# Attention and layer stages in one block: first tile projected in the last attention pass, weight splits spread over the first layer step, LayerNorm affine on ScalarE

**Profiler page.** How to read it: one execution, slowest core, us unless ns; L and a number is a source line. 1 busy time by engine, 2 the same in 40 slices (tenths; PEclk the granted TensorE clock), 3 DMA queues, 4 the chain that set the end, 5 groups by cost and what they waited for, 6 DMA issues and landing times.

```text
span 1464.4 us, 24262 instructions
## 1 busy us (share of the span) xinstructions
PE 1397.7 (95%) x7828; PEld 1066.0 (73%) x7828; DVE 961.4 (66%) x2664; ACT 853.1 (58%) x2175; POOL 754.2 (52%) x514
## 2 busy tenths in 40 slices
PE   5999978999999999999999999999999999999987
PEld 5778766677777777777776767777777777777766
DVE  5767657666666666667576767676766666666666
ACT  3555555564646465656566574747474747565763
POOL 2333336383837373737474643747373738383810
PEclk9999989999999999999999999999999999999998
DMA  7111020000000000000001010000000000000037
GB/s 213 30 57 52 20 68 1 1 1 1 0 0 0 0 0 0 0 0 0 0 1 46 14 59 1 1 0 0 0 0 0 0 0 0 0 0 0 0 106 238
DMA packets 35239, 33.28 MB, mean 23 GB/s; under 512 B 8364, under 2 KB 32896, under 8 KB 35200
## 3 DMA queue, kind: packets, MB, share of 16 engines
q1 hardware_dynamic: 35200, 32.79, 7.0%
HBM read 24.39 MB, written 8.39 MB: 22 GB/s over the span
## 4 chain that ended last, share of the span: by engine, by line
PE 72%; ACT 6%; issue 3%; DVE 1%; POOL 1%; DMA 1%; ACTq 0%; SPq 0%; DVEq 0%; POOLq 0%
PE l_psF L1271 9%; PE l_ring L1245 9%; PE l_psP L1245 9%; PE l_ring L1271 7%; PE l_ring L1340 7%; PE l_psP L1324 7%; PE l_psF L1358 6%; PE l_psS L1281 5%; ACT l_att L943 4%; PE l_psS L1293 4%; PE l_psF L1310 4%; PE l_ring L1281 2%; PE l_psS L1310 2%; PE l_psF L1252 1%; PE l_psF L1256 1%
## 5 line engine op out<-in xcount | busy, mean ns | idle before, releaser
L812 POOL TENSOR_TENSOR l_att<-l_att 128x1024 f32<-128x1024 f32 x64 | 154.1, 2408 | 322.6 <-DVE l_att L1054 322.6
L859 POOL TENSOR_TENSOR l_att<-l_att,l_rinv 128x1024 f32<-128x1024 f32 x64 | 121.2, 1894 | 66.9 <-DVE l_rinv L1111 66.0
L923 ACT ACTIVATE l_att<-l_psP 128x384 f32<-128x384 f32 (+1 forms) x128 | 70.2, 548 | 130.5 <-PE l_psP L1324 130.5
L828 POOL TENSOR_TENSOR l_u_lo<-l_att,l_u_hi 128x512 fp32r<-128x512 f32 x90 | 115.4, 1291 | 58.2 <-ACT l_u_hi L918 58.2
L1116 DVE COPY l_att<-l_psP 128x384 f32<-128x384 f32 (+1 forms) x128 | 78.8, 616 | 85.5 <-PE l_psP L1324 85.2
L1324 PE MATMUL l_psP<-ident,l_att 128*128 128x128 f32 x896 | 125.2, 280 | 2.2 <-DVE l_att L1116 1.5
L1324 PEld LDWEIGHTS l_psP<-ident,l_att 128*128 128x128 f32 x896 | 99.2, 142 | 32.1 <-issue 30.0
L819 POOL TENSOR_TENSOR l_att<-l_att,l_rn 128x1024 f32<-128x1024 f32 x64 | 121.6, 1913 | 0.0
L943 ACT ACTIVATE l_att<-l_psF,l_nb 128x256 f32<-128x256 f32 x256 | 117.8, 483 | 0.0
L1104 DVE CUSTOM_DVE_ANT_0 l_psF<-l_psF,w_mask 128x256 f32<-128x256 f32 x256 | 101.0, 455 | 24.2 <-issue 24.2
L1340 PE MATMUL l_ring<-l_att 128*64 128x256 f32 (+1 forms) x1024 | 111.5, 360 | 1.4 <-ACT l_att L923 1.4
(11 more groups left out here) (203 smaller groups left out, 4064.3 us busy)
## 6 DMA issues: line engine op xcount, KB each, us to landing
a_tables<-in_x SPq DMA_DIRECT2D x8, 512.0 KB, 4.2
scratch_s<-a_o SPq DMA_DIRECT2D x8, 512.0 KB, 3.0
l_att<-in_x SPq DMA_DIRECT2D x8, 512.0 KB, 8.7
l_att<-scratch_s SPq DMA_DIRECT2D x8, 512.0 KB, 9.7
out_dram<-l_att SPq DMA_DIRECT2D x7, 512.0 KB, 6.3
aw_stage<-in_wqkv SPq DMA_DIRECT2D x2, 768.0 KB, 7.5
l_att<-in_wqkv SPq DMA_DIRECT2D x2, 768.0 KB, 5.2
w_w_raw<-in_w SPq DMA_DIRECT2D x2, 640.0 KB
```

Of the source, the lines that this page charges most:

```text
L812: pool.tensor_tensor(rot[:, t, :], rot[:, t, :], t2[t % 2], ALU.add).then_inc(S["added"], 1)
L828: pool.tensor_tensor(U_lo[0:rows, j, :], gate_of(j, attn)[0:rows, :], U_hi[0:rows, j, :].bitcast(F32), ALU.subtract).then_inc(S["u_lo"], 1)
L859: pool.tensor_tensor(pr, pr, along(inv, 2 * P), ALU.mult).then_inc(S["p_done"], 1)
```

**Starting point.**

| | before |
| --- | --- |
| time, median of 3 (lowest to highest) | 1464.26 us (1463.81 to 1464.95) |
| profiled execution: its time, its span | 1466.16 us, 1464.4 us |
| busy in the span: PE, PEld, DVE, ACT, POOL | 1397.7, 1066.0, 961.4, 853.1, 754.2 us |
| PE, DVE, ACT, POOL busy in 400 to 560 us (160 us, steady layer steps) | 157.48, 106.67, 98.29, 93.40 us |
| PE, DVE, ACT, POOL busy in 230 to 270 us (40 us, first layer step) | 30.49, 25.99, 25.97, 28.25 us |
| PE busy and granted clock, 210 to 215 us | 0.20 us, 0.50 |
| PE busy and granted clock, 215 to 220 us | 3.24 us, 0.50 |
| chain that ended last, share of the span | PE 72%, ACT 6%, issue 3%, DVE 1%, POOL 1%, DMA 1% |

**Reference program.**

```python
xn = layernorm(x)
s  = softmax(causal(rot(xn @ wq.T) @ rot(xn @ wk.T).T / 16)) @ (xn @ wv.T)
y  = xn
for l in range(2):
    h = shift_token(y)                      # half of the features from the token before
    q, k, v = split(h @ wqkv[l])            # 8 heads x 64
    q, k = rotary_xpos(l2norm(q) * q_scale[l], l2norm(k) * k_scale[l])
    y = y + local_attention(q, k, v) @ wo[l]
    h = layernorm(shift_token(y)) * ln_g[l] + ln_b[l]
    a, g = split(h @ w1[l] + b1[l])
    y = y + (a * gelu(g)) @ w2[l] + b2[l]
return x + s * silu(y)
```

**Modification.** Both stages become functions that emit into one block, with shared PSUM and SBUF places. The first tile's q, k and v chunks of the first sequence are projected between the values of the last attention step. w_qkv of layer 0 is split in attention step 6; w_o, w_1 and w_2 in the first layer step. The LayerNorm gain and bias leave w_1 and b_1 and are applied to the activations by ScalarE, once into the high part and once in place; b1_products is gone. The products of the first hidden tile are ordered in two halves, those of the high part and those of the low part, with transposes between. The attention loop is unrolled by one more step.

```diff
 # weights
-        act.activation(self.w1_hi[:, k, :], stage[:, k, :], ACT.Copy, scale=self.gcol[:, layer, k:k + 1])
+        act.activation(self.w1_hi[:, k, :], stage[:, k, :], ACT.Copy)
-        dve.scalar_tensor_tensor(out=self.w1_lo[:, k, :], in0=stage[:, k, :], scalar=self.gcol[:, layer, k:k + 1],
-                                 in1=self.w1_hi[:, k, :].bitcast(F32), op0=ALU.mult, op1=ALU.subtract)
+        dve.tensor_tensor(self.w1_lo[:, k, :], stage[:, k, :], self.w1_hi[:, k, :].bitcast(F32), ALU.subtract)
-    def b1_products(self, pe, layer, stage, ps):
-    ...
-    def b1_columns(self, dve, layer, ps):
-    ...
 # attention stage
-            with e.Fori(1, B - 1) as i:
+        with e.Fori(1, B - 2) as i:
             step(i, True, True)
+        step(B - 2, True, True)
 ...
+        def prepare(i, part):
+            if isinstance(i, int) and i == B - 2:
+                W.high_wqkv(act, 0, stage_q, part)
         # scalar step: high(i) if front, else first_high(act); prepare(i, 0..2) between softmax, proj and out
-                if not front: W.high_wqkv / W.high_w1 / W.high_wo / W.high_w2 (act, 0, ...)
         # vector step
-                if not front: W.low_wqkv / W.low_w1 / W.low_wo / W.low_w2 (dve, 0, ...), W.b1_columns(dve, 0, psT)
+            if isinstance(i, int) and i == B - 2:
+                for c in range(3):
+                    W.low_wqkv(dve, 0, stage_q, c)
         # tensor step, after p_transposes(i, 0), scores(i, 3), values(i, 1)
             if front:
                 project(i, 0)
+            else:
+                first_projection(pe, 0)
 ...
-                if not front:
-                    W.b1_products(pe, 0, stage1, psT)
 # layer stage
+    def first_high(act):
+        act.activation(hhi[:, :, :], h_view(xT, 0), ACT.Copy).then_inc(S["h_hi"], 1)
+    def first_low(pool):
+        ge(pool, S["h_hi"], 1)
+        pool.tensor_tensor(hlo[:, :, :], h_view(xT, 0), hhi[:, :, :].bitcast(F32), ALU.subtract).then_inc(S["h_lo"], 1)
+    def first_projection(pe, c):
+        pe.wait_ge(C.a_proj, 2 * TT * B)
+        chunk(pe, 0, 0, c, 0)       # six matmuls 128x512 of tile 0, chunk c
 ...
             def high_f():
                 ge(act, S["hn_done"], i)
-                act.activation(fhi[:, :, :], dF, ACT.Copy).then_inc(S["f_hi"], 1)
+                for k in range(KD):
+                    last = act.activation(fhi[:, k, :], dF[:, k], ACT.Identity, scale=W.gcol[:, lf, k:k + 1], bias=W.bcol[:, lf, k:k + 1])
+                last.then_inc(S["f_hi"], 1)
+            def affine():
+                for k in range(KD):
+                    last = act.activation(dF[:, k], dF[:, k], ACT.Identity, scale=W.gcol[:, lf, k:k + 1], bias=W.bcol[:, lf, k:k + 1])
+                last.then_inc(S["affine_done"], 1)
 ...
+                scale(i, 1)          # POOL, now before low_f
             if attn and ffn:
-                low_f()              # waited for f_hi
+                low_f()              # waits for affine_done
 ...
+            # first layer step (attn and not ffn)
+            ACT: high_wo before evacuate(2), high_w1(0) after evacuate(3), high_w1(1) after q_evac(0), high_w2 at its end
+            DVE: memset of w_1's pad after rotate(0), low_wo after k_evac(0), low_w1 after k_evac(1) and k_evac(2)
+            POOL: low_w2 at its end
 ...
             for j in range(HT):      # DVE
-                    if ffn:
-                        gated(i, j, lf, attn)
                 if attn and j < TT:
                     k_evac(i, j)
+                if ffn:
+                    gated(i, j, lf, attn)
 ...
             for j in range(HT):      # PE
-                if ffn:
-                    hidden(i, j, attn)
+                if ffn and j == 0:
+                    hidden(i, j, attn, ("hi",))
+                elif ffn:
+                    hidden(i, j, attn)
                 if attn and j < TT:
                     transposes(i, j)
+                if ffn and j == 0:
+                    hidden(i, j, attn, ("lo",))
 ...
-                        if turn and u == UNITS + 1:
-                            W.b1_products(pe, 1, stage1, psS[:, N:2 * N])
-            pe.wait_ge(WS["wq_lo"], KD)
-            pe.wait_ge(WS["w1_lo"], KD)
-            pe.wait_ge(WS["wo_lo"], 1)
-            pe.wait_ge(WS["w2_lo"], 1)
```

More of the change, by code:

```diff
@@ L1 @@
+import math
 from contextlib import ExitStack
@@ L91, in __init__ @@
         self.bcol = sb("b", [P, LAYERS, KD])
-        self.b1raw = sb("b1raw", [P, LAYERS, W1T])
         self.b1col = sb("b1", [P, LAYERS, W1T])
@@ L97, in __init__ @@
         self.maskT = sb("mask", [P, 2 * P], BF16)
-        names = ("wq_in0 wq_in1 w1_in small tabs w1pad w2pad wo_in wo_hi wo_lo w2_in w2_hi w2_lo b1pad wq_hi wq_lo w1_hi w1_lo b1_ps b1_sb").split()
+        names = ("wq_in0 wq_in1 w1_in small tabs w1pad w2pad wo_in wo_hi wo_lo w2_in w2_hi w2_lo b1pad wq_hi wq_lo w1_hi w1_lo").split()
         self.S = {n: ctx.enter_context(nc.semaphore("w_" + n)) for n in names}
@@ L139, in load_small @@
                 full = b1[s * HID:s * HID + HFULL * P].rearrange("(j p) -> p j", p=P)
-                sp.dma_start(self.b1raw[:, l, s * HFULL:(s + 1) * HFULL], full, allow_slow_non_contiguous=True).then_inc(small, 16)
+                sp.dma_start(self.b1col[:, l, s * HFULL:(s + 1) * HFULL], full, allow_slow_non_contiguous=True).then_inc(small, 16)
                 rest = b1[s * HID + HFULL * P:(s + 1) * HID].rearrange("(p j) -> p j", j=1)
-                sp.dma_start(self.b1raw[s * GATE0:s * GATE0 + HREM, l, 2 * HFULL:W1T], rest, allow_slow_non_contiguous=True).then_inc(small, 16)
+                sp.dma_start(self.b1col[s * GATE0:s * GATE0 + HREM, l, 2 * HFULL:W1T], rest, allow_slow_non_contiguous=True).then_inc(small, 16)
@@ L144, with high_wqkv @@
     SMALL = 16 * (1 + LAYERS * (2 + 2 * 3 + 3 + 4))
-    def high_wqkv(self, act, layer, stage, k):
-        act.wait_ge(self.S[f"wq_in{k}"], 16 * (layer + 1))
-        act.activation(self.wq_hi[:, k, :], stage[:, k, :], ACT.Copy).then_inc(self.S["wq_hi"], 1)
+    def high_wqkv(self, act, layer, stage, c):
+        for k in range(KD):
+            act.wait_ge(self.S[f"wq_in{k}"], 16 * (layer + 1))
+        cols = slice(c * INNER, (c + 1) * INNER)
+        act.activation(self.wq_hi[:, :, cols], stage[:, :, cols], ACT.Copy).then_inc(self.S["wq_hi"], 1)
@@ L151, in high_w1 @@
     def high_w1(self, act, layer, stage, k):
         act.wait_ge(self.S["w1_in"], 64 * (layer + 1))
[L153 to L159, removed]
+        act.activation(self.w1_hi[:, k, :], stage[:, k, :], ACT.Copy).then_inc(self.S["w1_hi"], 1)
@@ L161, in low_w1, with low_wqkv @@
+    def low_wqkv(self, dve, layer, stage, c):
+        dve.wait_ge(self.S["wq_hi"], 3 * layer + c + 1)
+        cols = slice(c * INNER, (c + 1) * INNER)
+        dve.tensor_tensor(self.wq_lo[:, :, cols], stage[:, :, cols], self.wq_hi[:, :, cols].bitcast(F32), ALU.subtract).then_inc(self.S["wq_lo"], 1)
     def low_w1(self, dve, layer, stage, k):
         dve.wait_ge(self.S["w1_hi"], KD * layer + k + 1)
-        dve.scalar_tensor_tensor(out=self.w1_lo[:, k, :], in0=stage[:, k, :], scalar=self.gcol[:, layer, k:k + 1],
-                                 in1=self.w1_hi[:, k, :].bitcast(F32), op0=ALU.mult, op1=ALU.subtract).then_inc(self.S["w1_lo"], 1)
+        dve.tensor_tensor(self.w1_lo[:, k, :], stage[:, k, :], self.w1_hi[:, k, :].bitcast(F32), ALU.subtract).then_inc(self.S["w1_lo"], 1)
@@ L190, in low_w2 @@
         last.then_inc(self.S["w2_lo"], 1)
-    def b1_products(self, pe, layer, stage, ps):
[L193 to L198, removed]
-    def b1_columns(self, dve, layer, ps):
-        dve.wait_ge(self.S["b1_ps"], layer + 1)
-        dve.tensor_tensor(self.b1col[:, layer, :], ps[:, 0:W1T], self.b1raw[:, layer, :], ALU.add).then_inc(self.S["b1_sb"], 1)
@@ L680, in layers_block, with __init__ @@
[L680 to L686 removed]
+class Shared:
+    def __init__(self, ctx, nc):
+        def sb(name, shape, dt=F32):
+            place = up32(nc.sbuf_base)
+            return place, ctx.enter_context(nc.sbuf_tensor("l_" + name, shape, dt))
         def pb(name, n=1):
             return ctx.enter_context(nc.psum_tensor("l_" + name, [P, 512 * n], F32))
[L691 to L1444 removed]
@@ new lines, in __init__ @@
+        self.att_at, self.att = sb("att", [P, 2, B * TT * D])
+        self.ffn_at, self.ffn = sb("ffn", [P, 6, N])
+        self.u_hi_at, self.u_hi = sb("u_hi", [P, HT, N], F32R)
+        self.u_lo_at, self.u_lo = sb("u_lo", [P, HT, N], F32R)
+        self.ring = [pb("ring0"), pb("ring1")]
+        self.psS = pb("psS", 2)
+        self.psP = pb("psP", 2)
+        self.psF = pb("psF", 2)
+        self.zero = sb("zero", [P, 1])[1]
+        self.a_proj = ctx.enter_context(nc.semaphore("a_proj_sb"))
@@ L1454, in build, with _ @@
         W = Weights(ctx, nc, io)
-        attention_block(nc, ctx, io, W, xT, ident, identb, ones, epsc)
-        layers_block(nc, ctx, io, W, xT, ident, identb, ones, epsc)
+        C = Shared(ctx, nc)
```

(23 more changed lines are left out.)

2151 lines of the change are left out of this document (1079 added, 1072 removed).

**Effect.** Run time stayed within half a per cent, down by 0.36%.

| | before | after |
| --- | --- | --- |
| time, median (lowest to highest) | 1463.92 us (1463.34 to 1464.95) | 1458.78 us (1457.35 to 1461.67) |
| ratio after to before, 95% interval | | 0.9964 (0.9955 to 0.9974) |
| span of the profiled execution | 1464.4 us | 1459.1 us |

The kernel became 5.1 us faster; the forecast was 17 us. Laying TensorE's rows of the two traces side by side by the same matmuls shows where time was won and lost. "Last values" is the start of the last attention value products, "mean n" the start of the feed-forward mean matmul in layer step n; each number is the difference of two starts.

What follows compares the result with a forecast made beforehand. The prediction took TensorE to bound the kernel, busy 157.48 of 160 us in steady layer steps, so only its work and waits count. The sum was 1464.3 - 14.5 - 6.7 + 3 + 1 = 1447 us, range 1438 to 1456.

Steps and rivals of the forecast that it cites:

- The seam: Between attention and layer blocks: 13.1 us without needed TensorE work and about 1.6 us of low clock go, 14.5 us put on it.
- The bias products of the layer change: Layer 1's 44 matmuls, in the stream of a step that TensorE limits, go whole: 6.7 us saved.
- The w_qkv splits in attention step 6: They load ScalarE and VectorE with some 5 us each, of which 1 us should reach TensorE.
- The splits in the first layer step: VectorE takes the low parts of w_o and w_1 between the key copies, 4.6 us; 3 us charged.
- The affine: In each of 16 steps ScalarE gains 1.7 us, four activations for one copy; nearly nothing expected in time.
- strongest rival: Affine delays ScalarE's last evacuations; TensorE waits 1.7 us sixteen times (27 us), ending near 1474 us; slower by over 0.2%: 0.05.

**Why the forecast of 1447 us was wrong.**

The measured time was 1458.8 us, a gain of 5.1 us (ratio 0.9964, 0.9955 to 0.9974) where 17 us were forecast. The main cause: the change puts ScalarE and VectorE work in front of copies that TensorE waits for, and this gives back most of what the closed seam (13.5 us) and the layer change without bias products (10.2 us) bring. Of these 23.7 us it loses 2.9 us up to the last attention values, 8.9 us in the first layer step, and 6.7 us in the steady steps and the last one. The largest piece is the LayerNorm affine on ScalarE, 10 us, of which reorderings in the steady steps make up some 3 us. Without it the kernel took 1448.8 us. With it, but with ScalarE's first query copy moved ahead of the last norm's Ln/Exp pair and the Gelu table load, it took 1447.3 us.

- The seam (forecast -14.5 us): right within 1 us. The forecast took the 13.1 us between the last attention values and the first layer projection as gone, and 1.6 us of low clock. The last projection ended 10.6 us earlier (224.5 us against 235.1), although the last values, apart from the 4.2 us of projections moved ahead of them, came 2.9 us late for other reasons; together 13.5 us.
- The bias products of the layer change (forecast -6.7 us): the products were sized right, but the low clock behind them was left out. The kernel before without them was 6.4 us faster, with 6.8 us gone from that step and nothing at the seam, where the products only filled a wait. That this is the 6.7 us of the forecast is partly luck: at the place itself 8.3 us went, because the matmuls behind the products no longer ran 0.43 us apart, and 1.5 us were lost in front of it at a granted clock of 0.86 that the kernel before did not have. In the changed kernel the place gave 9.6 us and the whole step 10.2 us, 3.5 us more than forecast. TensorE's 2.45 us wait for the first exponentials of the step also fell to 0.41 us, with the w_o split now between the softmax units, but with the affine in front of it the part of the step ahead of the place gained 0.6 us net. No run separates these.
- The w_qkv splits in attention step 6 (forecast +1 us): mis-sized. TensorE waited 2.7 us, and 2.3 us were left of it at the last values, since each of the three subtractions took 2.29 us instead of 1.22 us. With only GpSimd's table products moved one step later they took 1.22 us, the wait was gone, and the kernel took 1453.8 us, 5.0 us less; half of that came in the first layer step, for a reason that stays open. The wait can cost more: in three of the five traces that have it (not in that of the changed kernel) the granted clock was then 0.57 to 0.58 from 174 to 178 us, and about 1.6 us more went.
- The splits in the first layer step (forecast +3 us): the second large miss. Of the 10.6 us lead after the projections 1.7 us were left at the next step's mean matmul; 8.9 us were lost. The traces show three things. The subtractions of w_o and w_1 took 8.3 us, not the 4.6 us that they took with GpSimd idle. The high part of w_1, 1.36 us on ScalarE, stood before the first query copy, which already waited for the last norm; this was not in the sum at all, and TensorE's hole in front of the transposes grew from 2.22 to 4.40 us. And TensorE's clock fell to half behind the holes (0.66 on average over 30 us, where it had been 0.89); no run separates what the clock took from what the waits took. With the w_1 low parts left out the stage was 6.1 us shorter and the kernel took 1454.1 us; with the query copy ahead of the norm's pair and the high part it was 5.1 us shorter. The pieces overlap and don't add up. Moving the splits behind the softmax instead brought nothing (1458.8 us): they held up the next mean matmul there, and the clock had fallen to 0.50 all the same.
- The affine (forecast: nearly nothing): the failed step. The argument was that ScalarE is busy only 98 of 160 us and that the first hidden tile can begin on the high part. The second half fits the runs: without the affine a steady step is 0.23 us shorter than before, with this order and two smaller reorderings. The first half is no argument: an average share says nothing of one queue at one moment. Four activations of 0.80 us (0.69 us had been taken) instead of one of 1.06 us push the last norm, the 1.28 us table load, the Gelu and then the query copy back by 0.8 us. In the kernel before, the copy ended 0.6 us ahead of the transposes that read it; now TensorE waits. The step grows from 74.54 us (without the affine) to 75.12 us, of which the trace shows 0.38 us as a wait; the last step, which has no attention to hide it, loses 2.1 us. In all 10 us. The forecast named this as its strongest rival, with the whole 1.7 us paid in each of 16 steps, 27 us: right in the wait, wrong in the size, since only what exceeds the slack is paid.

That the queue and not the amount of work is what costs in a steady step is shown by the run that moved the copy: all affine work stays and the steady step is back at 74.55 us.

That the kernel without the affine (1448.8 us) comes near the forecast of 1447 us is partly luck. The first layer step took 5.9 us too much and the w_qkv splits over 1 us, and 3.5 us at the layer change and 0.23 us in each steady step, neither of them forecast, made up for most of it.

The Trainium skill, page "SBUF — State Buffer", section "Who interferes with whom", says that a VectorE instruction with both inputs in SBUF contends with GpSimd instructions that read SBUF, by an exclusive lock and not by sharing. The traces agree: 2.29 against 1.22 us for the same subtraction, and in the run in which the two low parts of w_1 were cut to 16 columns each subtraction ended within 0.04 us of GpSimd's instruction. The Trainium skill's page "ScalarE: Activation LUTs", section "What ACT_TABLE_LOAD costs", puts an activation at 186 ns + 0.833 ns a column + 93 ns for each per-partition operand, that is an estimate of 0.80 us for 512 columns with a scale and a bias; the trace has 0.797 to 0.812 us.

**What to carry to other kernels.**

Before work is moved into "idle" time of an engine, look at its queue at that very place: what stands behind the new instruction, who waits for it, and how much slack that wait has; a copy that frees or feeds TensorE belongs ahead of norms and table loads that nobody waits for yet. Take the price of a two-input VectorE instruction from a place where GpSimd does the same as at the new place. A closed hole is only worth its full length if nothing behind it opens a new one, for in these traces TensorE's clock also fell there.

**What the runs showed of the hardware.**

- VectorE subtractions with both inputs in SBUF and GpSimd at work beside them: 128x1024 in 2.29 us (1.22 us with GpSimd idle), 128x1408 in 2.97 and once in 4.94 us (1.62 us), and 128x16 in 1.52 us. The last ended together with GpSimd's instruction, so the extra time is a wait and not a slower rate. GpSimd pays as well: its w_2 split took 3.51 us alone and 4.84 us beside VectorE's.
- VectorE copies out of PSUM kept 0.68 us in the same stretch.
- The wait that a trace shows can be less than what the step pays: 0.38 us are shown, but the matmul group behind the wait starts 0.56 us later in its step than without the affine.
- The 44 matmuls of one column each took 7.2 us in the layer-change step of the kernel before. The granted clock fell to 0.50 while they ran, and the matmuls behind them ran 0.43 us apart instead of 0.23 us.
